# First queries and values after the eleventh feed-forward pair, powers alone on GpSimd, folded weights one pair sooner

## The chip, the cores and the metric

The kernel runs on one core of one Trainium2 chip. The metric is the device time of one execution in microseconds, taken as the median of several runs of the same program.

## The reference, cut to what matters

The input x has 4 batches of 1024 tokens with 128 channels (4096 tokens, 32 tiles of 128). One layer adds an attention branch and a feed-forward branch to x, both fed by the same normalised xn:

```python
xn = layernorm(x)                                    # no weights
# attention branch
Wm = W_attn + (lora_attn_A @ lora_attn_B).reshape(W_attn.shape)      # 384 x 128
xa = xn @ Wm.T
xa = (xa - mean(xa)) * rsqrt(var(xa) + 1e-5) * bn_gamma + bn_beta    # over all 4096 tokens
q, k, v = split(xa, 3)
att = softmax(causal(q @ k.T / sqrt(128)))
y = (att @ v) @ W_proj.T @ (W_proj + lora_proj_A @ lora_proj_B).T
# feed-forward branch, 128 -> 512 -> 128, weights quantised to -1, 0, 1
h = gelu(xn @ absmean(W_fc).T)
h = layernorm(h) * ln_w + ln_b
z = h @ absmean(ffn_W_proj).T
out = x + y + z
```

## The kernel before, in words

Every engine runs its own list of instructions in order, written out by hand, and waits on semaphores for the others. Operands of TensorE are mostly float16 pairs: an upper half and a lower half (the remainder), so a product is three products of halves.

The work goes through three stages. In the first, VectorE takes the statistics of the 32 tiles of x, GpSimd raises variances to the power -1/2 (`ln_norm`), ScalarE and GpSimd normalise, TensorE transposes the tiles and sums the Gram matrix of xn, and the weights are quantised. The batch norm needs only this Gram matrix: `norm_sums` (VectorE) forms variance and mean of each output channel from it, and GpSimd turns them into a scale and an offset for each channel (tile `bn`, 128 x 11 x 3: column 0 the mean square, 1 the mean, 5 the root, 6 the scale, 8 the offset, 9 and 10 products for the queries).

The second stage is the feed-forward branch in 16 pairs of tiles (`ffn` 0 to 15). A pair goes: up products on TensorE (`ffn_up`, L857 and L858, four of 512 columns), GELU and upper half on ScalarE (`gelu` L441, `g_high` L449), statistics on VectorE (`f_stats` L628 and L632), lower half on GpSimd (`split_low` L348, two arrays of 128 x 1024), two DMA transposes from the SP queue (`transposed` L279), down products on TensorE (`ffn_down` L913, L914, L918, 24 of 128 columns), and the addition into x on VectorE (`ffn_finish` L640). The list STREAM sets the order of the steps on all engines; the back part of pair k - 5 (AHEAD = 5) follows the front part of pair k. `ffn_finish(m)` also needs the inverse deviation `f_rs` of its group of four pairs (8 tiles): `inverse_std` on GpSimd after `split_low` of pairs 3, 7, 11 and 15, three operations (L355 to L357). TensorE's down product m waits until finish m - 2 has freed its bank. The GELU of pair m waits until the lower half and the statistics of pair m - 4 are done.

Within this stage the weights of the attention branch are prepared:

- GpSimd, after `split_low(4)`: nine small operations on `bn` (L384 to L393), the batch-norm power among them.
- ScalarE, ahead of pair 8: `scaled_weights` (L496, L497).
- TensorE, after down product 3 (in the step of pair 8): `folded_weights` (L933 to L939) into bank 5, which folds keys into queries (M = Wq' Wk) and both projections into the values (U).
- VectorE: `weight_maxima` (L696 to L700) at the end of step 8, which writes `m_diag`; TensorE in step 9, after the up products: `maxima_across` (L945), which spreads the maxima over the partitions; VectorE ahead of step 9's statistics: `weight_scales` (L706 to L717); ScalarE ahead of pair 10: `split_weights`, upper halves and bias; VectorE ahead of step 10's statistics: `weights_low` (L722, L724), lower halves.

Then `("qu", g)` computes queries (L951 to L953) and values (L959 to L961) for four tiles; ScalarE and VectorE split them (`q_high`, `u_high`, `q_low` L730, `u_low` L735). In the third stage 19 attention units (`att`) of up to eight key tiles follow: scores (L973 to L976), row maximum (L745, L749), exponentials (L527), lower half (L348), transposes, product with the values (L997, L998, L1006), finish (L759, L764).

PSUM has eight banks. Banks 6 and 7 take the results of the back parts. Banks 0 to 5 form a ring of three slots of two banks from the first query step on: every entry of STREAM takes the next slot, and `slot_free` makes TensorE wait until the entry three places earlier has been read. The first query step takes the slot of the weight preparation (banks 4 and 5), so it waits for both lower halves of `weights_low` and for the biases:

```python
else:
    pe.wait_ge(m_split, 3)
    pe.wait_ge(bias_done, GT + 2)
```

## Time and profile before

| what | value |
|---|---|
| median of 2 runs | 139.4 us (139.19 to 139.62) |
| the profiled execution | 138.04 us, its span 136.2 us |
| TensorE (PE) busy | 123.0 us, 90% |
| VectorE (DVE) busy | 108.1 us, 79% |
| ScalarE (ACT) busy | 111.5 us, 82% |
| GpSimd (POOL) busy | 110.4 us, 81% |
| chain that ended last, by engine | PE 56%, POOL 15%, DVE 10%, issue 7%, ACT 5%, DMA 2% |

Times of the trace count from the span's start. The shares are means over all three stages. Matmuls are pipelined and overlap in the records, so that the duration of one (0.38 us for 512 columns) is longer than the step from one to the next (0.22 us); the distance between starts shows what they cost.

### The profile page before, as it was taken

Reading aid. Unit: us, or ns where it says so; the run is one execution under the profiler, and the core shown is the slowest. Engines: PE = TensorE matmul, PEld = TensorE weight load, DVE = VectorE, ACT = ScalarE, POOL = GpSimd, SP = SyncE. Lnnn points to the kernel's source line nnn. Section 1 sums busy time; section 2 is a strip of 40 time slices with the busy share of each in tenths; the row PEclk is TensorE's granted clock in tenths of the full one; section 3 lists DMA queues with packets and bytes.
Section 4 is the critical chain, followed back from the end, with each engine's and each line's share of the span. In section 5 each row is a group of like instructions: output and inputs, shape, how many; then the busy total and the mean of one; then the engine's idle time right before and its main releaser. Section 6 shows DMA issues by size and latency. Waiting matters only on the chain.

```text
span 136.2 us, 3846 instructions
## 1 busy us (share of the span) xinstructions
PE 123.0 (90%) x1377; PEld 98.9 (73%) x1377; DVE 108.1 (79%) x368; ACT 111.5 (82%) x182; POOL 110.4 (81%) x106
## 2 busy tenths in 40 slices
PE   5959988893999899999999999999999699999980
PEld 5859766670879667777788878877687568878870
DVE  0788999999695779998998499499597786895652
ACT  4079899989887699999959998998969978999500
POOL 4396749999989999999999986979994979699400
PEclk9977999999999999999999999999999999999999
DMA  4997004299954899999999999899999999999525
GB/s 136 274 302 273 0 5 77 47 171 189 177 114 82 165 146 217 187 144 194 188 121 228 192 126 196 174 132 210 191 116 243 233 144 219 229 172 217 135 77 154
DMA packets 76418, 22.47 MB, mean 165 GB/s; under 512 B 67888, under 2 KB 76080, under 8 KB 76400
## 3 DMA queue, kind: packets, MB, share of 16 engines
q1 hardware_dynamic: 75504, 21.64, 90.3%
q10 hardware_dynamic: 896, 0.59, 1.5%
q8 instruction: 11, 0.18, 0.5%
q14 instruction: 7, 0.06, 0.2%
HBM read 3.35 MB, written 2.10 MB: 40 GB/s over the span
## 4 chain that ended last, share of the span: by engine, by line
PE 56%; POOL 15%; DVE 10%; issue 7%; ACT 5%; DMA 2%; POOLq 1%; DVEq 0%; ACTq 0%
POOL e_split L348 8%; PE banks L973 5%; PE banks L975 5%; PE banks L974 5%; PE banks L913 4%; PE banks L918 4%; PE banks L914 4%; PE banks L997 4%; PE banks L1006 4%; PE banks L998 3%; PE banks L828 3%; DMA x_sb<-x_dram 2%; PE banks L825 2%; DVE nmax L745 2%; PE banks L858 2%
## 5 line engine op out<-in xcount | busy, mean ns | idle before, releaser
L348 POOL TENSOR_TENSOR e_split<-e,e_split 128x1024 f16<-128x1024 f32 (+1 forms) x35 | 72.3, 2077 | 7.6 <-ACT e L527 7.1
L745 DVE TENSOR_REDUCE nmax<-banks 128x1 f32<-128x1024 f32 (+7 forms) x32 | 23.0, 752 | 9.3 <-PE banks L976 9.2
L527 ACT ACTIVATE e_split<-banks,nbias,amax 128x1024 f16<-128x1024 f32 (+7 forms) x32 | 25.4, 840 | 5.9 <-DVE nbias L749 5.9
L527 ACT ACTIVATE e<-banks,nbias,amax 128x1024 f32<-128x1024 f32 (+7 forms) x32 | 25.4, 846 | 0.0
L628 DVE BATCH_NORM_STATS2 fst<-e 128x6 f32<-128x512 f32 x32 | 20.5, 681 | 1.7 <-ACT e L441 1.6
L997 PE MATMUL banks<-u_hi,eT 128*128 128x129 f16 x144 | 19.6, 220 | 0.6 <-DVE x_sb L764 0.3
L913 PE MATMUL banks<-w_hi,eT 128*128 128x128 f16 x128 | 17.7, 219 | 2.5 <-POOL w_lo L372 2.5
L998 PE MATMUL banks<-u_lo,eT 128*128 128x128 f16 x144 | 19.6, 219 | 0.0
L441 ACT ACTIVATE e<-banks 128x512 f32<-128x512 f32 x32 | 17.3, 598 | 1.2 <-PE banks L858 1.1
L914 PE MATMUL banks<-w_lo,eT 128*128 128x128 f16 x128 | 17.7, 219 | 0.0
L449 ACT ACTIVATE e_split<-e 128x1024 f16<-128x1024 f32 x16 | 17.0, 1061 | 0.4
L973 PE MATMUL banks<-xT_hi,qT_hi 128*128 128x512 f16 (+3 forms) x48 | 15.6, 326 | 1.1 <-DVE qT_lo L730 1.1
L913 PEld LDWEIGHTS banks<-w_hi,eT 128*128 128x128 f16 x128 | 12.5, 98 | 4.7 <-issue 3.0
L974 PE MATMUL banks<-xT_lo,qT_hi 128*128 128x512 f16 (+3 forms) x48 | 15.6, 326 | 0.0
L975 PE MATMUL banks<-xT_hi,qT_lo 128*128 128x512 f16 (+3 forms) x48 | 15.4, 326 | 0.0
L997 PEld LDWEIGHTS banks<-u_hi,eT 128*128 128x128 f16 x144 | 14.0, 98 | 1.7 <-DVE x_sb L764 0.5
L998 PEld LDWEIGHTS banks<-u_lo,eT 128*128 128x128 f16 x144 | 14.1, 98 | 0.0
L1006 PE MATMUL banks<-u_hi,eT 128*128 128x129 f16 x144 | 13.4, 220 | 0.0
L914 PEld LDWEIGHTS banks<-w_lo,eT 128*128 128x128 f16 x128 | 12.5, 98 | 1.1
L427 ACT ACTIVATE xn_ring<-x_sb,ln_nb,ln_r 128x128 f32<-128x128 f32 x21 | 9.0, 490 | 5.1 <-POOL ln_nb L320 5.1
L318 POOL TENSOR_TENSOR ln_r<-ln_arg,neg_half 128x4 f32<-128x4 f32 (+1 forms) x6 | 7.3, 1222 | 6.6 <-DVE ln_arg L608 5.2
L857 PE MATMUL banks<-wq_fc,xT_hi 128*128 128x512 f16 x32 | 12.2, 380 | 0.3 <-ACT e L441 0.3
(160 smaller groups left out, 305.6 us busy)
## 6 DMA issues: line engine op xcount, KB each, us to landing
out_dram<-x_sb SPq DMA_DIRECT2D x6, 256.0 KB, 2.6
x_sb<-x_dram SPq DMA_DIRECT2D x4, 256.0 KB, 4.4
x_sb<-x_dram SPq DMA_DIRECT2D x2, 512.0 KB, 6.8
eT<-e_split SPq DMA_TRANSPOSE x64, 3.4
w_sb<-w_dram SPq DMA_DIRECT2D x1, 775.0 KB, 8.0
w_sb<-w_dram SPq DMA_DIRECT2D x1, 256.0 KB, 5.1
lora_sb<-lora_dram ACTq DMA_DIRECT2D x1, 192.0 KB, 3.9
out_dram<-x_sb ACTq DMA_DIRECT2D x1, 192.0 KB, 2.1
```

Source lines behind the costliest of these rows:

```text
L348: nc.gpsimd.tensor_tensor(e_split[:, buf, 1, 0:width(k)], e32[:, buf, 0:width(k)], e_split[:, buf, 0, 0:width(k)], ALU.subtract).then_inc( ...
L527: last = nc.scalar.activation(to[:, P * first:P * (first + i + 1)], scores_of(a, first, i + 1), ACT.Exp, bias=nbias[:, a % S_BUFS, s:s + 1 ...
L628: nc.vector.bn_stats(fst[:, n, :], e32[:, m % E_BUFS, H * t:H * (t + 1)]).then_inc(fst_done, 1)
L745: seq.mark(nc.vector.tensor_reduce(nmax[:, k % S_BUFS, s:s + 1], scores_of(k, first, i + 1), axis=AXX, op=ALU.max, negate=True))
L913: mm(to, eT[:, buf, 0, HC * t + c, :], w_hi[:, c, :], start=(c == 0), stop=False)
L914: mm(to, eT[:, buf, 0, HC * t + c, :], w_lo[:, c, :], start=False, stop=False)
L973: mm(to, qT_hi[:, query], xT_hi[:, keys], start=opens, stop=False, skip_group_check=True)
L974: mm(to, qT_hi[:, query], xT_lo[:, keys], start=False, stop=False, skip_group_check=True)
L975: mm(to, qT_lo[:, query], xT_hi[:, keys], start=False, stop=hi < end, skip_group_check=True)
L997: mm(to, eT[:, buf, 0, first + j, :], u_hi[:, n, 0:SUM_COL], start=(j == 0), stop=False)
L998: mm(to[:, 0:C], eT[:, buf, 0, first + j, :], u_lo[:, n, :], start=False, stop=False)
L1006: last = mm(to, eT[:, buf, 1, first + j, :], u_hi[:, n, 0:SUM_COL], start=False, stop=(j == i))
```

## The change

The order of steps: the first queries follow pair 10 instead of pair 11, the query steps alternate with pairs 11 to 14 instead of 12 to 15, and pair 15 follows pair 14 directly. The ring starts at pair 11 and runs through its slots backwards, so that pair 11 still gets banks 2 and 3. The preparation of the weights up to the maxima is one pair sooner: `scaled_weights` ahead of pair 7 instead of 8, `folded_weights` in step 7 instead of 8, `weight_maxima` at the beginning of step 8 instead of its end. `maxima_across`, `weight_scales`, `split_weights` and `weights_low` keep their places.

GpSimd keeps only the powers: one operation in `inverse_std`, and the batch-norm power after the subtraction of pair 3 and the first `inverse_std` instead of after the subtraction of pair 4. VectorE takes the rest: one operation at the end of every fourth `f_stats`, five at the end of `norm_sums`, and the new function `norm_scales` (seven operations on one column each) after the back part of step 5. The factor of `f_rs` goes inside the power as the square of its inverse (`ffn_scale[:, 2:3]`, one more operation in `lnw_scales`), so its floor is 1e-18 instead of 1e-30. The mean is kept with the opposite sign.

```diff
--- before.py
+++ after.py
@@ -58,12 +58,13 @@
 XT_BANKS = [5, 6]
 UP_BANKS = 4
 PREP_BANK = 5
-STREAM = ([("ffn", k) for k in range(5, 12)]
-          + [("qu", 0), ("ffn", 12), ("qu", 1), ("ffn", 13), ("qu", 2), ("ffn", 14), ("qu", 3), ("ffn", 15)]
+STREAM = ([("ffn", k) for k in range(5, 11)]
+          + [("qu", 0), ("ffn", 11), ("qu", 1), ("ffn", 12), ("qu", 2), ("ffn", 13), ("qu", 3), ("ffn", 14), ("ffn", 15)]
           + [("att", 0), ("att", 1), ("att", 2), ("qu", 4), ("att", 3), ("att", 4), ("att", 5), ("qu", 5), ("att", 6), ("att", 7),
              ("att", 8), ("qu", 6), ("att", 9), ("att", 10), ("att", 11), ("qu", 7)]
           + [("att", a) for a in range(12, NU)])
 RING_FROM = STREAM.index(("qu", 0))
+FIRST_RING = 11
 RING_AT = {item: at - RING_FROM for at, item in enumerate(STREAM)}
 STORES = {3: [(4, 4)], 4: [(0, 4)], 7: [(8, 4)], 8: [(12, 4)], 12: [(20, 4)], 16: [(16, 4)], 18: [(24, 2)]}
 ACT_STORES = {17: [(26, 3), (30, 2)], 18: [(29, 1)]}
@@ -117,7 +118,7 @@
         lnw_diag = sb("lnw_diag", [P, P])
         m_diag = sb("m_diag", [P, 2, P])
         lnw_s = sb("lnw_s", [P, HC])
-        ffn_scale = sb("ffn_scale", [P, 2])
+        ffn_scale = sb("ffn_scale", [P, 3])
         wm = sb("wm", [P, 3, C])
         wmT = sb("wmT", [P, 3 * C])
         woT = sb("woT", [P, C])
@@ -141,7 +142,6 @@
         fst = sb("fst", [P, NT, 6])
         f_mv = sb("f_mv", [P, NT, 2])
         f_arg = sb("f_arg", [P, NT])
-        f_r = sb("f_r", [P, NT])
         f_rs = sb("f_rs", [P, NT])
         qT_hi = sb("qT_hi", [P, TOKENS], F16)
         qT_lo = sb("qT_lo", [P, TOKENS], F16)
@@ -178,10 +178,10 @@
         lnw_spread, lnw_all, lnw_done = sem("lnw_spread"), sem("lnw_all"), sem("lnw_done")
         wln_done, wsum_done, wcentred_done, whi_done, wlo_done = (
             sem("wln_done"), sem("wsum_done"), sem("wcentred_done"), sem("whi_done"), sem("wlo_done"))
-        h_done, gelu_done, fst_done, fmv_done, fr_done, ffin_done = (
-            sem("h_done"), sem("gelu_done"), sem("fst_done"), sem("fmv_done"), sem("fr_done"), sem("ffin_done"))
-        gram_cp, bn_z, bn_sums, bn_w, m_mm = (
-            sem("gram_cp"), sem("bn_z"), sem("bn_sums"), sem("bn_w"), sem("m_mm"))
+        h_done, gelu_done, fst_done, fmv_done, farg_done, fr_done, ffin_done = (
+            sem("h_done"), sem("gelu_done"), sem("fst_done"), sem("fmv_done"), sem("farg_done"), sem("fr_done"), sem("ffin_done"))
+        gram_cp, bn_z, bn_sums, bn_root, bn_w, m_mm = (
+            sem("gram_cp"), sem("bn_z"), sem("bn_sums"), sem("bn_root"), sem("bn_w"), sem("m_mm"))
         m_spread, m_all, m_scale, m_split, bias_done = (
             sem("m_spread"), sem("m_all"), sem("m_scale"), sem("m_split"), sem("bias_done"))
         q_mm, qhi_done, qlo_done = sem("q_mm"), sem("qhi_done"), sem("qlo_done")
@@ -233,7 +233,7 @@
 
         def slot_of(kind, n):
 
-            return (RING_AT[(kind, n)] + S_BUFS - 1) % S_BUFS
+            return (S_BUFS - 1 - RING_AT[(kind, n)]) % S_BUFS
 
         def scores_of(k, first, count):
 
@@ -250,7 +250,7 @@
 
         def up_bank(n):
 
-            if n // 2 >= 12:
+            if n // 2 >= FIRST_RING:
                 return 2 * slot_of("ffn", n // 2) + n % 2
             return n % 2 if n < 8 else n % UP_BANKS
 
@@ -351,10 +351,8 @@
             def inverse_std(half):
 
                 at = slice(2 * GT * half, 2 * GT * (half + 1))
-                pool.wait_ge(fmv_done, 2 * GT * (half + 1))
-                seq.link(nc.gpsimd.tensor_scalar(f_arg[:, at], f_mv[:, at, 1], LN_EPS, None, ALU.add))
-                seq.link(nc.gpsimd.tensor_tensor(f_r[:, at], f_arg[:, at], neg_half[:, 0:2 * GT], ALU.pow))
-                nc.gpsimd.tensor_scalar(f_rs[:, at], f_r[:, at], ffn_scale[:, 0:1], None, ALU.mult).then_inc(fr_done, 1)
+                pool.wait_ge(farg_done, half + 1)
+                nc.gpsimd.tensor_tensor(f_rs[:, at], f_arg[:, at], neg_half[:, 0:2 * GT], ALU.pow).then_inc(fr_done, 1)
 
             def bias_add(g):
 
@@ -377,21 +375,10 @@
                     pool.wait_ge(wq_pf_done, 1)
                     pool.wait_ge(lnw_done, 1)
                     nc.gpsimd.tensor_tensor(w_ln[:], wq_pf[:], lnw_s[:].unsqueeze(2).broadcast_to([P, HC, C]), ALU.mult).then_inc(wln_done, 1)
-                if k == 4:
-
-                    pool.wait_ge(w_in, 16)
+                if k == 3:
+
                     pool.wait_ge(bn_sums, 4)
-                    seq.link(nc.gpsimd.tensor_tensor(bn[:, 2, :], bn[:, 1, :], bn[:, 1, :], ALU.mult))
-                    seq.link(nc.gpsimd.tensor_tensor(bn[:, 3, :], bn[:, 0, :], bn[:, 2, :], ALU.subtract))
-                    seq.link(nc.gpsimd.tensor_scalar(bn[:, 4, :], bn[:, 3, :], 0.0, BN_EPS, ALU.max, ALU.add))
-                    seq.mark(nc.gpsimd.tensor_tensor(bn[:, 5, :], bn[:, 4, :], neg_half[:, 0:3], ALU.pow))
-                    seq.settle()
-                    seq.link(nc.gpsimd.tensor_tensor(bn[:, 6, :], gamma_c, bn[:, 5, :], ALU.mult))
-                    seq.link(nc.gpsimd.tensor_tensor(bn[:, 7, :], bn[:, 1, :], bn[:, 6, :], ALU.mult))
-                    seq.link(nc.gpsimd.tensor_tensor(bn[:, 8, :], beta_c, bn[:, 7, :], ALU.subtract))
-                    seq.mark(nc.gpsimd.tensor_tensor(bn[:, 9, 0:1], bn[:, 6, 0:1], bn[:, 6, 1:2], ALU.mult))
-                    nc.gpsimd.tensor_tensor(bn[:, 10, 0:1], bn[:, 8, 0:1], bn[:, 6, 1:2], ALU.mult).then_inc(bn_w, 1)
-                    seq.settle()
+                    nc.gpsimd.tensor_tensor(bn[:, 5, :], bn[:, 4, :], neg_half[:, 0:3], ALU.pow).then_inc(bn_root, 1)
                 if k == 9:
                     nc.gpsimd.affine_select(out=ident_bf[:], in_=ident_bf[:], compare_op=ALU.not_equal, fill=1.0,
                                             base=0, pattern=[[-1, P]], channel_multiplier=1).then_inc(consts, 1)
@@ -542,7 +529,7 @@
                 elif kind == "att":
                     exps(k)
                 else:
-                    if k == 8:
+                    if k == 7:
                         scaled_weights()
                     if k == 10:
                         split_weights()
@@ -614,8 +601,9 @@
 
                 dve.wait_ge(lnw_all, 1)
                 seq.link(nc.vector.tensor_reduce(lnw_abs[:, 1:2], banks[:, 2, 0:P], axis=AXX, op=ALU.max))
-                seq.link(nc.vector.tensor_scalar(ffn_scale[:, 0:1], lnw_abs[:, 1:2], 1.0 / ZS, 1e-30, ALU.mult, ALU.max))
+                seq.link(nc.vector.tensor_scalar(ffn_scale[:, 0:1], lnw_abs[:, 1:2], 1.0 / ZS, 1e-18, ALU.mult, ALU.max))
                 seq.link(nc.vector.reciprocal(ffn_scale[:, 1:2], ffn_scale[:, 0:1]))
+                seq.mark(nc.vector.tensor_scalar(ffn_scale[:, 2:3], ffn_scale[:, 1:2], ffn_scale[:, 1:2], None, ALU.mult))
                 for c in range(HC):
                     last = nc.vector.tensor_scalar(lnw_s[:, c:c + 1], lnw_c[:, c:c + 1], ffn_scale[:, 1:2], None, ALU.mult)
                 last.then_inc(lnw_done, 1)
@@ -630,6 +618,12 @@
                     n = 2 * m + t
                     dve.wait_ge(fst_done, n + 1)
                     nc.vector.bn_aggr(f_mv[:, n, :], fst[:, n, :]).then_inc(fmv_done, 1)
+                if m % 4 == 3:
+                    at = slice(2 * m - 6, 2 * m + 2)
+                    seq.settle()
+                    dve.wait_ge(fmv_done, 2 * m + 2)
+                    nc.vector.tensor_scalar(f_arg[:, at], f_mv[:, at, 1], LN_EPS, ffn_scale[:, 2:3],
+                                            ALU.add, ALU.mult).then_inc(farg_done, 1)
 
             def ffn_finish(m):
 
@@ -686,7 +680,29 @@
                     nc.vector.tensor_tensor_reduce(out=bn_prod[:, j, :], in0=zb[:, j, 0:C], in1=wm[:, j, :],
                                                    scale=1.0 / (XS * XS * TOKENS), scalar=0.0, op0=ALU.mult, op1=ALU.add,
                                                    accum_out=bn[:, 0, j:j + 1]).then_inc(bn_sums, 1)
-                nc.vector.tensor_scalar(bn[:, 1, :], zb[:, :, C], 1.0 / (XS * TOKENS), None, ALU.mult).then_inc(bn_sums, 1)
+                seq.mark(nc.vector.tensor_scalar(bn[:, 1, :], zb[:, :, C], -1.0 / (XS * TOKENS), None, ALU.mult))
+                seq.settle()
+                dve.wait_ge(bn_sums, 3)
+                for j in range(3):
+                    seq.mark(nc.vector.tensor_scalar(bn[:, 2, j:j + 1], bn[:, 1, j:j + 1], bn[:, 1, j:j + 1], bn[:, 0, j:j + 1],
+                                                     ALU.mult, ALU.subtract))
+                seq.settle()
+                seq.link(nc.vector.tensor_scalar(bn[:, 3, :], bn[:, 2, :], 0.0, BN_EPS, ALU.min, ALU.subtract))
+                nc.vector.tensor_scalar(bn[:, 4, :], bn[:, 3, :], -1.0, None, ALU.mult).then_inc(bn_sums, 1)
+
+            def norm_scales():
+
+                dve.wait_ge(w_in, 16)
+                dve.wait_ge(bn_root, 1)
+                for j in range(3):
+                    seq.mark(nc.vector.tensor_scalar(bn[:, 6, j:j + 1], gamma_c[:, j:j + 1], bn[:, 5, j:j + 1], None, ALU.mult))
+                seq.settle()
+                for j in (0, 2):
+                    seq.mark(nc.vector.tensor_scalar(bn[:, 8, j:j + 1], bn[:, 1, j:j + 1], bn[:, 6, j:j + 1], beta_c[:, j:j + 1],
+                                                     ALU.mult, ALU.add))
+                seq.mark(nc.vector.tensor_scalar(bn[:, 9, 0:1], bn[:, 6, 0:1], bn[:, 6, 1:2], None, ALU.mult))
+                seq.settle()
+                nc.vector.tensor_scalar(bn[:, 10, 0:1], bn[:, 8, 0:1], bn[:, 6, 1:2], None, ALU.mult).then_inc(bn_w, 1)
 
             m_ps, u_ps = banks[:, PREP_BANK, 0:C + 1], banks[:, PREP_BANK, C + 1:2 * C + 1]
 
@@ -788,10 +804,12 @@
                         weight_scales()
                     if k == 10:
                         weights_low()
+                    if k == 8:
+                        weight_maxima()
                     f_stats(k)
                     back(k - AHEAD)
-                    if k == 8:
-                        weight_maxima()
+                    if k == 5:
+                        norm_scales()
                 elif kind == "att":
                     row_max(k)
                     if lows is not None:
@@ -846,7 +864,7 @@
             def ffn_up(*tiles):
 
                 for n in tiles:
-                    if n // 2 >= 12:
+                    if n // 2 >= FIRST_RING:
                         slot_free("ffn", n // 2)
                     else:
                         wait(pe, gelu_done, n - 1 if n < 10 else n + 1 - UP_BANKS)
@@ -1028,7 +1046,7 @@
                     if k == 9:
                         maxima_across()
                     back(k - AHEAD)
-                    if k == 8:
+                    if k == 7:
                         folded_weights()
                 elif kind == "att":
                     if k == 0:
```

## Rows read from the trace of the kernel before

**Rows 1.** The page of the profile, busy time in all.

```profile
PE 123.0 (90%) x1377; PEld 98.9 (73%) x1377; DVE 108.1 (79%) x368; ACT 111.5 (82%) x182; POOL 110.4 (81%) x106
```

**Rows 2.** The chain of waits: start, duration, what.

```profile
41.77 0.39 ACT wv_scaled L497
...
45.11 0.62 DVE m_diag L700 x2
45.78 0.70 PE banks L945 x2
...
108.04 0.67 DVE qT_lo L730
```

**Rows 3.** By stretch: length, PE, PEld, DVE, ACT, POOL, granted clock, DMA share, GB/s.

```profile
52.20:66.28 14.08, 14.08 (x176) 10.78 (x173) 13.45 (x37) 13.44 (x22) 13.89 (x12) 1.00 1.16 179
66.28:107.70 41.42, 41.42 (x504) 32.26 (x500) 33.40 (x93) 37.05 (x52) 36.17 (x22) 1.00 1.10 178
```

**Rows 4.** TensorE's timeline: start, duration, instruction, idle before it and releaser.

```profile
34.21 0.22 PE L913 MATMUL banks<-w_hi,eT 128*128 128x128 f16 x1 [2.50 <-POOL w_lo L372]
...
42.21 0.49 PE L933 MATMUL banks<-ident 128*128 128x128 f32 x2
...
44.32 0.38 PE L857 MATMUL banks<-wq_fc,xT_hi 128*128 128x512 f16 x1
...
45.78 0.70 PE L945 MATMUL banks<-m_diag,ones 128*128 128x256 f32 x2 [0.43 <-DVE m_diag L700]
...
47.65 0.38 PE L857 MATMUL banks<-wq_fc,xT_hi 128*128 128x512 f16 x1
...
49.85 0.38 PE L857 MATMUL banks<-wq_fc,xT_hi 128*128 128x512 f16 x1
...
50.85 0.23 PE L913 MATMUL banks<-w_hi,eT 128*128 128x128 f16 x1
...
52.20 0.38 PE L951 MATMUL banks<-xT_hi,m_hi 128*128 128x512 f16 x1
```

**Rows 5.** GpSimd's timeline, 34 to 48 us.

```profile
34.27 1.67 POOL L356 TENSOR_TENSOR f_r<-f_arg,neg_half 128x8 f32<-128x8 f32 x1
36.04 0.31 POOL L357 TENSOR_SCALAR f_rs<-f_r,ffn_scale 128x8 f32<-128x8 f32 x1
...
38.41 0.19 POOL L384 TENSOR_TENSOR bn<-bn 128x3 f32<-128x3 f32 x1
...
39.31 0.89 POOL L387 TENSOR_TENSOR bn<-bn,neg_half 128x3 f32<-128x3 f32 x1
...
41.38 6.31 POOL L348 TENSOR_TENSOR e_split<-e,e_split 128x1024 f16<-128x1024 f32 x3
```

**Rows 6.** VectorE's timeline, 24 to 52 us.

```profile
24.49 0.58 DVE L620 TENSOR_SCALAR lnw_s<-w_sb,ffn_scale 128x1 f32<-128x1 f32 x4
...
33.76 0.16 DVE L689 TENSOR_SCALAR bn<-banks 128x3 f32<-128x3 f32 x1
...
46.51 0.42 DVE L706 TENSOR_REDUCE amax<-banks 128x2 f32<-128x256 f32 x1 [0.79 <-PE banks L945]
...
47.79 1.28 DVE L628 BATCH_NORM_STATS2 fst<-e 128x6 f32<-128x512 f32 x2
...
50.19 0.61 DVE L640 SCALAR_TENSOR_TENSOR x_sb<-banks,f_rs,x_sb 128x128 f32<-128x128 f32 x2 [0.90 <-POOL f_rs L357]
...
50.97 0.34 DVE L724 SCALAR_TENSOR_TENSOR u_lo_w<-banks,amax,u_hi_w 128x128 f16<-128x128 f32 x1
```

**Rows 7.** ScalarE's timeline, around the scaled weights.

```profile
41.46 0.40 ACT L496 ACTIVATE wq_scaled<-wm,bn 128x128 f32<-128x128 f32 x1 [0.90 <-POOL bn L393]
```

**Rows 8.** The transposes: duration in ns, first and last start.

```profile
L279 SPq DMA_TRANSPOSE eT<-e_split x64: 1231/1287/2198, 20.7 to 124.4; - x64
```

**Rows 9.** VectorE and GpSimd side by side, 9 to 10 us.

```profile
9.81 0.17 DVE L608 TENSOR_SCALAR ln_arg<-ln_mv 128x4 f32<-128x4 f32 x1
...
9.26 1.01 POOL L318 TENSOR_TENSOR ln_r<-ln_arg,neg_half 128x4 f32<-128x4 f32 x1
```

## The prediction

> **What bounds the kernel now.** I read the page's totals first. TensorE is busy for 90% of the span, and VectorE, ScalarE and GpSimd for 79 to 82% each [rows 1]. TensorE's granted clock is 1.00 (its level of 2.4 GHz) in the stretches below [rows 3]. So four engines stand close together, and the share alone does not say which of them a change must relieve. The chain of waits does: up to 45.78 us it wanders between GpSimd, ScalarE and VectorE (the batch-norm power, then the scaled weights at 41.77, statistics, and the maxima at 45.11), and from the product of the maxima at 45.78 it stays on TensorE until the lower half of the last queries at 108.04 [rows 2]. The table by stretch confirms this: from the first queries (52.20) to the first scores (66.28) TensorE is busy 14.08 of 14.08 us, and from there to 107.70 41.42 of 41.42 us [rows 3]. The other engines have gaps in both. Behind 107.70 every wait in the chain starts from a score product of TensorE, so it moves with it.
>
> The kernel is therefore a fixed quantity of TensorE work behind the last place where TensorE stands still, and the question is only how many idle microseconds of TensorE lie before 52.20 and whether the change removes them. The TensorE timeline gives them [rows 4]. Work on the down products begins at 34.21, after 2.50 us of waiting for w_lo. From then on a pair costs 2.20 us (47.65 to 49.85): its up products have 4 x 512 columns and its down products 24 x 128, so by columns 0.88 and 1.32 us. The folded weights cost 2.11 (42.21 to 44.32). The product of the maxima is ready at 44.32 + 0.88 = 45.20 but starts at 45.78: 0.58 idle. It holds TensorE until 47.65 - 1.32 = 46.33, so 0.55. Down product 6 starts at 50.85 instead of 49.85 + 0.88 = 50.73: 0.12 idle. With the 0.04 or so at 42.21 (39.95 + 0.88 + 1.32 = 42.15) that is about 0.75 us in all. This is the most that this stage can give.
>
> **Part 1: GpSimd loses small operations.** A group of inverse deviations costs GpSimd 2.4 us (33.95, where w_lo ends, to 36.04 + 0.31), of which the power is 1.67; the addition, the multiplication and their settling go, so 0.7 us a group, four groups. The batch-norm weights cost it 38.41 to 41.38, 3.0 us, of which the power is 0.89: 2.1 us less [rows 5]. In sum 4.9 us of GpSimd's time. Its worth on the path is nothing by itself: after 45.78 GpSimd's results have slack. It matters in one place, the wait of VectorE's finish of pair 4 for the second group of deviations, which holds the finish to 50.19 after 0.90 us idle, and behind it the lower weight halves, done at 50.97 + 0.34 = 51.31 [rows 6]. New times on GpSimd: w_lo ends at 33.95 as before; power 33.95 to 35.62; batch-norm power 35.65 to 36.55; subtractions of 2.13 us (three take 6.31) for pairs 4 to 7 until 45.0; second power until 46.7. Before, it was there just ahead of 50.19, where the finish starts. w_lo, the operation that really gates TensorE at 34.21, is ahead of all this and does not move.
>
> **Part 2: VectorE gets them.** A small operation with immediate constants takes 0.16 us, four with a scalar from memory 0.58 in a row, about 0.45 for three [rows 6]. The form with two scalars from memory is not in the trace; from the rows it lies between 0.12 (the step of those four) and 0.34 (lower halves, 128 columns and two operands), and I take 0.15, since it has one column. At 0.34 the five that are new (norm_sums and norm_scales) would add 1.0 us, and the folding would slip by a few tenths. One more in lnw_scales (0.07 in the row) comes at 24.5, and GpSimd begins w_ln, which waits for lnw_s, when its own subtraction is over (25.2) against 25.14 for the scales: hidden, 0 to 0.05 if not. f_arg is 0.2 us after pairs 3, 7, 11, 15. In norm_sums three operations, then two settled ones: 0.45 + 0.2 + 0.2 and a first wait, 1.0 us, so statistics of pair 5 start near 34.8 instead of just behind the one at 33.76. They end at 36.2; the first finish no longer waits for GpSimd (35.62 against 36.04 + 0.31 = 36.35 before) and starts at 36.2. Then norm_scales waits for the root (36.55) and costs 0.45 + 0.45 + 0.2 and settling, 1.2 us: done at 38.0. Behind it in VectorE's queue stand the statistics of pair 6, at 37.9, some 0.9 us later than before, finish 1, the statistics of pair 7 and f_arg; they are done at 42.0. Who waits for them is TensorE's down products 3 and 4 (42.9 and 45.7, they need finishes 1 and 2 at 39.9 and 42.0) and GpSimd's second power (45.0, needs f_arg at 41.5). That is the cover; without it each microsecond would fall on TensorE. Before, VectorE stood idle ahead of the statistics of pair 8 because ScalarE waited 0.90 us for the batch-norm weights [rows 7]; that gap pays for it.
>
> **Part 3: folded weights one pair sooner.** ScalarE scales the two weights after pair 6 (38.3 to 39.0: 41.46 to 41.77 + 0.39 before, so 0.7 us for the two, then after a wait of 0.90) [rows 2, 7]. TensorE ends down product 2 at 39.95, so the folding need not wait, by 1.0 us. It runs 39.95 to 42.06, then up 8 (42.94), down 3 (44.26), up 9 (45.14). The product of the maxima needs m_diag: VectorE starts the maxima at 42.3, when the folding has landed, and they take 1.1 us (44.6 to 45.11 + 0.62 before) [rows 2], so 43.4. It runs 45.14 to 45.69, 0.64 us sooner than before, with no idle. ScalarE pays: GELU of pair 8 waits for up 8 until about 42.7, and came right behind the scaled weights before. Pairs 9 and 10 are again in step with TensorE, so this costs nothing later.
>
> **Part 4: queries one pair sooner.** Down 4 ends at 47.01, up 10 at 47.89, down 5 at 49.21, and now queries(0) stands there instead of pair 11. It needs the lower weight halves. VectorE: row maxima at 45.14 + 0.73 = 45.87 (0.73 as from 45.78 to 46.51), the scales 1.28 (46.51 to 47.79), so statistics of pair 9 at 47.15; these take 1.28 [rows 6] and their aggregation 0.13 more, so finish 4 starts at 48.56; finish and lower halves together are 1.12 (50.19 to 51.31), done at 49.68. ScalarE's upper halves and biases are done at 48.4 and the second power at 46.7, so neither sets it. TensorE waits 49.21 to about 49.7: **0.5 us new idle**. Before, pair 11 (2.20 us) covered this. Queries and values 1.32 (3.52 for a pair with queries, that is 14.08 / 4, less 2.20), then pair 11: 49.7 + 1.32 + 2.20 = 53.2. Before, the same work was done at 52.20 + 1.32 = 53.52. Gain 0.3 us.
>
> Behind this the ring has the same distances, only its slots run backwards. Each pair-with-queries step takes 3.52 on TensorE against about 3.3 on ScalarE and VectorE; ffn 12 needs the values' lower half (52.8) at 54.5. At the end pairs 14 and 15 follow each other without queries between; ScalarE has a little less than TensorE's 2.20 us for a pair (it kept up with it from 47.65 on), so it ends pair 15 near 67.1, about where it was, and the exponentials of unit 0 still finish some 2.5 us before TensorE wants the slot back. The SP queue has the same 64 transposes, 1.29 us each to issue [rows 8]; a pair's two take 2.6, more than TensorE's 2.20, so the queue falls behind and an earlier start of GpSimd's halves helps it. Pair 6's low part was subtracted by 41.38 + 2 x 2.1 = 45.6 and served a down product at 50.85 [rows 4, 5]; now it is 42.9 for one at about 51.9. Hidden.
>
> **The sum.** 0.64 (maxima sooner) - 0.5 (queries wait) + 0.12 (no wait for finish 4) = about 0.3 us. The profiled execution took 138.04 us (span 136.2 and 1.84 around it), which would become 137.75. The median of the runs, 139.4, lies 1.36 above it; taking the same difference, 139.1.
>
> **Rivals.** (A) The sum, 139.1. (B) The 0.5 us do not appear, because small VectorE operations overlap more than I allow or the finish of pair 4 comes early: the whole 0.75 is gained, 138.6; slack that appears on VectorE before the first row maximum (about 1 us) might bring a few tenths more. For it: the finish loses a wait of 0.90 [rows 6]. Against: row maxima, scales, statistics, finish and lower halves are a chain of 3.8 us from the maxima's product, and TensorE has only 3.5 to 4.1 us of work beside it. (C) The change does not bring the maxima forward: norm_scales is later than 38.0 by more than the 1.6 us of cover, and from there each microsecond is one of TensorE. At 0.6 us over, the 0.64 is gone, about 139.6. Against it: the operations are known and short. (D) Slower: a VectorE operation from memory to memory cannot run while a GpSimd operation does. Then norm_sums' five wait out the first power (34.05 to 35.65), the batch-norm power ends at 37.4, norm_scales meets the subtraction of pair 4 and starts at 39.5, is done at 40.7; scaled weights 41.5 instead of 39.0, folding 1.6 us late, lower halves at 51.3, pair 11 done at 54.85 against 53.52: 1.3 us slower, 140.7. It decides once the folding slips by more than 0.3 us beyond 39.95. The trace speaks against it: VectorE's tensor-scalar of 128x4 at 9.81 took 0.17 us in the middle of a GpSimd power (9.26 to 10.27) [rows 9], and four of 128x1 at 24.49 ran within a subtraction.
>
> The Trainium skill, page "SBUF — State Buffer", section "Who interferes with whom", says that tensor_scalar can enter a two-port mode and that then whichever of VectorE and GpSimd comes second is blocked fully until the other's instruction ends. By that rule rival D's time would hold; the 0.17 us at 9.81 do not agree with it for operands of this size.
>
> **Chances.** A 0.52, B 0.19, C 0.16, D 0.07. About 2% (2.8 us) is what a measurement of this kernel tells from no change, and no case reaches it; what I don't see gets the last 0.06, half on each side. The range: from B with the spread of the runs (0.43 between the two) and its few tenths more, 138.1, to C with the same, 139.9; it leaves out D and part of B.
>
> **What the profile of the changed kernel would show.** TensorE: folding at 39.95 without a wait, the maxima's product near 45.1 with no idle before it, first queries near 49.7 after about 0.5 us idle put down to u_lo_w or m_lo, first scores near 66.0. GpSimd: w_lo at 32.8 as before, second power done near 46.7. VectorE: no waits for f_rs in the first three groups. I am wrong if the folding waits for the scaled weights, if w_lo moves, if the queries' wait is absent or over 1 us, or if TensorE shows a gap between 53 and 107.

## The result and the profile after

The changed kernel takes 140.3 us (median of 24 runs, 139.61 to 142.19); the kernel before, run beside it, 138.78 us (median of 23, 137.6 to 139.98). The ratio is 1.0121, 95% interval 1.0096 to 1.0146: 1.2% slower, 1.5 us by the medians, where 0.3 us faster was forecast. 140.3 also lies above the stated range of 138.1 to 139.9. The difference is smaller than the 2% that the prediction gave as the least a measurement tells from no change, but the interval leaves no change out. The profiled execution took 140.26 us with a span of 138.4. Where this section compares times within the two profiled executions, their spans are 136.2 and 138.4.

The page of the changed kernel, busy time and TensorE's granted clock in 40 slices, against [rows 1]:

```profile
PE 123.8 (90%) x1377; PEld 99.6 (72%) x1377; DVE 114.7 (83%) x385; ACT 111.6 (81%) x182; POOL 106.7 (77%) x90
...
PEclk9968999999599999999999999999999999999998
```

GpSimd lost 3.7 us of busy time; the 4.9 expected also counted the gaps between its operations. VectorE gained 6.6 us for 17 more instructions, 0.39 us each, where the working priced them at 0.12 to 0.2. And one slice near 35 us shows about half the clock. VectorE's time is where the forecast broke; the low clock is a companion that has to be taken out of the comparison before the sum closes.

VectorE's timeline of the changed kernel (start, duration, instruction), against [rows 6]:

```profile
24.50 0.21 DVE L606 TENSOR_SCALAR ffn_scale<-ffn_scale 128x1 f32<-128x1 f32 x1
...
31.88 1.11 DVE L625 TENSOR_SCALAR f_arg<-f_mv,ffn_scale 128x8 f32<-128x8 f32 x1
...
38.06 0.45 DVE L698 TENSOR_SCALAR bn<-w_sb,bn 128x1 f32<-128x1 f32 x3
...
42.80 0.67 DVE L625 TENSOR_SCALAR f_arg<-f_mv,ffn_scale 128x8 f32<-128x8 f32 x1
...
48.66 0.58 DVE L733 TENSOR_TENSOR amax<-m_bias,amax 128x1 f32<-128x1 f32 x1
...
51.33 0.34 DVE L740 SCALAR_TENSOR_TENSOR u_lo_w<-banks,amax,u_hi_w 128x128 f16<-128x128 f32 x1
...
56.37 1.86 DVE L625 TENSOR_SCALAR f_arg<-f_mv,ffn_scale 128x8 f32<-128x8 f32 x1
...
69.77 1.17 DVE L625 TENSOR_SCALAR f_arg<-f_mv,ffn_scale 128x8 f32<-128x8 f32 x1
```

GpSimd's timeline of the same execution, against [rows 5]:

```profile
25.35 1.04 POOL L377 TENSOR_TENSOR w_ln<-wq_pf,lnw_s 128x512 f32<-128x512 f16 x1
...
30.84 2.13 POOL L348 TENSOR_TENSOR e_split<-e,e_split 128x1024 f16<-128x1024 f32 x1 [0.25 <-ACT e_split L436]
...
37.13 8.40 POOL L348 TENSOR_TENSOR e_split<-e,e_split 128x1024 f16<-128x1024 f32 x4
45.48 1.64 POOL L355 TENSOR_TENSOR f_rs<-f_arg,neg_half 128x8 f32<-128x8 f32 x1
47.08 4.23 POOL L348 TENSOR_TENSOR e_split<-e,e_split 128x1024 f16<-128x1024 f32 x2
...
56.07 2.13 POOL L348 TENSOR_TENSOR e_split<-e,e_split 128x1024 f16<-128x1024 f32 x1 [1.48 <-ACT e_split L436]
...
66.63 4.28 POOL L348 TENSOR_TENSOR e_split<-e,e_split 128x1024 f16<-128x1024 f32 x2 [1.39 <-ACT e_split L436]
```

Read the two together. f_arg starts at 31.88 and ends at 32.99, and GpSimd's subtraction ends at 30.84 + 2.13 = 32.97. The one at 56.37 ends at 58.23, the subtraction at 58.20; the one at 69.77 ends at 70.94, the pair of subtractions at 70.91. The one at 42.80 ends at 43.47; four subtractions from 37.13 put a boundary at 37.13 + 3 x 2.10 = 43.4. Each f_arg, of 128 x 8 elements, ends 0.02 to 0.04 us behind an instruction of GpSimd. The three operations on 128x1 at 38.06 took 0.45, as forecast, in the middle of a subtraction.

The chain of waits of the changed kernel (start, duration, what), against [rows 2]:

```profile
47.03 0.45 PE banks L963 x2
47.50 0.44 DVE amax L722
...
48.68 0.56 DVE amax L733
...
51.42 0.26 DVE u_lo_w L740
...
56.43 1.71 issue
...
69.83 1.02 issue
...
77.89 0.39 PE banks L991
```

Before, the chain was on TensorE from 45.78 on. Now it is on VectorE from 47.50 to about 73, and the two pieces called issue (1.71 at 56.43, 1.02 at 69.83) lie inside the third and the fourth f_arg of the timeline above. TensorE's timeline, against [rows 4]:

```profile
46.86 0.59 PE L963 MATMUL banks<-m_diag,ones 128*128 128x256 f32 x2
...
51.73 0.39 PE L969 MATMUL banks<-xT_hi,m_hi 128*128 128x512 f16 x1 [0.73 <-DVE u_lo_w L740]
```

The product of the maxima runs at 46.86, not at 45.14. Its delay is not VectorE's doing: the folding was there at 41.73 instead of 39.95, because TensorE worked at half its clock for most of 34.5 to 38.5. This is the row of that stretch (the 0.59 is the granted clock):

```profile
34.50:38.50 4.00, 4.00 (x35) 2.90 (x33) 3.90 (x21) 2.49 (x4) 3.37 (x3) 0.59 1.14 137
```

In the profile before, the same stretch had 1.00:

```profile
34.50:38.50 4.00, 4.00 (x54) 3.17 (x52) 2.86 (x11) 3.55 (x6) 3.90 (x4) 1.00 1.12 130
```

The clock fell behind the 2.5 us in which TensorE stands still for w_lo, and both kernels have this wait; experiment 1, the kernel before with another order, shows the low clock there too. Two things therefore had to be told apart: what the change costs, and how often an execution meets the low clock.

### The profile page after: what moved, and what is told of

Its sections match the earlier page's. It is cut to its first block, busy times and chain, and to the rows that moved or that the text cites. A ratio compares the mean times of both kernels' runs of the same rounds, so it can differ in the third digit from the quotient of the medians.

```text
span 138.4 us, 3852 instructions
## 1 busy us (share of the span) xinstructions
PE 123.8 (90%) x1377; PEld 99.6 (72%) x1377; DVE 114.7 (83%) x385; ACT 111.6 (81%) x182; POOL 106.7 (77%) x90
## 4 chain that ended last, share of the span: by engine, by line
PE 44%; DVE 25%; issue 8%; POOL 7%; ACT 6%; DMA 6%; SPq 2%; DVEq 0%; ACTq 0%; POOLq 0%
DVE fst L616 6%; PE banks L1015 5%; PE banks L1024 5%; PE banks L991 4%; PE banks L1016 4%; PE banks L993 4%; PE banks L992 4%; DMA eT<-e_split 3%; DVE x_sb L634 3%; DVE ln_st L588 3%; DMA x_sb<-x_dram 3%; DVE qT_lo L746 2%; PE banks L931 2%; PE banks L932 2%; PE banks L936 2%
## 5 line engine op out<-in xcount | busy, mean ns | idle before, releaser
L931 PE MATMUL banks<-w_hi,eT 128*128 128x128 f16 x128 | 18.3, 223 | 2.5 <-POOL w_lo L370 2.5
L932 PE MATMUL banks<-w_lo,eT 128*128 128x128 f16 x128 | 18.3, 223 | 0.0
L875 PE MATMUL banks<-wq_fc,xT_hi 128*128 128x512 f16 x32 | 12.7, 396 | 0.3 <-ACT e L428 0.3
L876 PE MATMUL banks<-wq_fc,xT_lo 128*128 128x512 f16 x32 | 12.6, 395 | 0.0
```

What stands on the lines that cost most here:

```text
L931: mm(to, eT[:, buf, 0, HC * t + c, :], w_hi[:, c, :], start=(c == 0), stop=False)
L932: mm(to, eT[:, buf, 0, HC * t + c, :], w_lo[:, c, :], start=False, stop=False)
```

## The experiments

Experiments 1 to 4, 5 to 8 and 9 to 12 are three series, each on one chip with the kernel before beside it, and a ratio is to the kernel before of the same series. The executions of the kernel before fall in a lower and an upper group, with nearly the same medians on all three chips: 138.26, 138.14 and 138.27 us the lower, 139.33, 139.36 and 139.37 the upper. So times of two series can be compared to about 0.1 us, but how many executions of a short row fall in the upper group moves its median.

**1. The order alone.** The kernel before with the new STREAM, FIRST_RING and the ring backwards.

```diff
-STREAM = ([("ffn", k) for k in range(5, 12)]
-          + [("qu", 0), ("ffn", 12), ("qu", 1), ...
+STREAM = ([("ffn", k) for k in range(5, 11)]
+          + [("qu", 0), ("ffn", 11), ("qu", 1), ...
```

> The kernel before with the new order of steps and the ring backwards, nothing else. Theory 1 (the queries now wait for VectorE's lower weight halves): these are done at 51.3 us as before, TensorE stands at the first queries at 49.85, so it is idle about 1.4 us there, less the 0.12 that it waited ahead of down product 6: 1.3 us slower, ratio about 1.009. Theory 2 (the loss of the change is in the operations moved to VectorE alone): 1.000. Theory 3 (TensorE's clock dip after 35 us is what was lost): 1.000, and the same dip wherever it shows.

Measured: 140.13 us, ratio 1.0087 (1.0056 to 1.0118). The size is theory 1's, but its profile had the low clock too (0.68 from 34.5 to 38.5, and the folding's product with wq_scaled at 43.6 instead of 42.5) and the queries' wait was only 0.31 us there, so this run alone doesn't show the mechanism. Experiment 11 does.

**2. The order back.** The changed kernel with the old STREAM and ring.

> The changed kernel with the old order of steps and the old ring; folded weights stay one pair sooner, GpSimd keeps only the powers. Theory 1: no wait at the first queries (pair 11 covers it), the product of the maxima is bounded by VectorE near 45.2; what stays is the late first row maximum: 0.0 to 0.4 us faster than before, ratio 0.997 to 1.000. Theory 2: still slower, about 1.008 to 1.012, since VectorE's waits for GpSimd are all there.

Measured: 139.81 us, ratio 1.0069 (1.0033 to 1.0104). Theory 1 alone falls: by the ratios, 0.7 of the 1.2% stays with the old order. Theory 2's 1.008 to 1.012 is missed too, from below. The wait has moved to an up product, which needs the values' lower half, which stands in VectorE's queue behind the third f_arg (1.62 us in this run). TensorE, this kernel:

```profile
58.22 0.39 PE L875 MATMUL banks<-wq_fc,xT_hi 128*128 128x512 f16 x1 [0.50 <-DVE u_lo L751]
```

**3. f_arg on GpSimd, the rest as changed.**

```diff
-                pool.wait_ge(farg_done, half + 1)
+                pool.wait_ge(fmv_done, 2 * GT * (half + 1))
+                seq.link(nc.gpsimd.tensor_scalar(f_arg[:, at], f_mv[:, at, 1], LN_EPS, ffn_scale[:, 2:3], ALU.add, ALU.mult))
...
-                if m % 4 == 3:
-                    ...
```

> The changed kernel, only f_arg (add and multiply, 128x8) goes back to GpSimd ahead of its power. If f_arg on VectorE is held by GpSimd's subtraction until that ends (1.11, 0.67, 1.86, 1.17 us against 0.2), VectorE is 1.4 us sooner at the maxima, TensorE sets the maxima's product (45.2), and the lower halves are done near 50.1: about 0.9 us less than the changed kernel at the first queries and 0.3 at the first row maximum, ratio to before 1.002 to 1.005. If f_arg's length is nothing that counts: 1.011 as the change.

Measured: 139.93 us, ratio 1.0046 (1.0002 to 1.0091), inside the first theory's 1.002 to 1.005. This agreement is weak evidence: four of the twelve executions lie at 137.81 to 138.50 and eight at 139.79 to 140.60, so the number depends on how many fall in each group. Experiment 10 repeats it without that. The profiled execution, one of the four, kept the full clock and had a span of 135.7 us, half a microsecond under the kernel before; the first queries ran at 49.30, 0.31 us of wait ahead of them, where the prediction had 49.7 and 0.5.

**4. Both back.** f_arg on GpSimd and the old order.

> Both undone: old order, f_arg on GpSimd; the batch-norm arithmetic stays on VectorE and the folding one pair sooner. Theory 1 and the held f_arg together: TensorE idle only at w_lo, the 0.6 at the maxima and the 0.12 ahead of down product 6 are gone: 0.5 to 0.7 us faster than before, ratio 0.995 to 0.997. If the remaining small operations on VectorE are the loss: 1.000 or above.

Measured: 138.86 us, ratio 0.9953 (0.9908 to 0.9998), inside the expected 0.995 to 0.997. The twelve runs fall in two groups, 137.18 to 137.59 and 138.83 to 139.30, with nothing between. The kernel before has two as well (in this series 137.7 to 138.5 and 138.9 to 139.6, and one at 140.5). The next three test whether the low clock near 35 us makes them.

**5. The kernel before, TensorE kept busy.**

```diff
                     pe.wait_ge(gram_cp, 1)
+                    for _ in range(10):
+                        mm(banks[:, 7, :], xT_hi[:, tokens(0)], wq_fc[:], start=True, stop=True)
                     pe.wait_ge(whi_done, 1)
```

> The kernel before with ten more products of 512 columns (nobody reads them) between the last up products of the first stage and the wait for w_lo, so that TensorE works through most of the 2.5 us that it stood idle. Theory C (TensorE's granted clock falls to 1.2 GHz for some 3.4 us after this idle stretch in a part of the executions, 1.3 to 1.7 us each time): every execution is as the quicker group of before, 137.6 to 138.5, median near 138.0, ratio about 0.992, and clock 1.00 from 34.5 to 40 us. Without theory C (the two groups come from elsewhere): the same spread, ratio 1.000.

Measured: 138.15 us, ratio 0.995 (0.9917 to 0.9984). Ten of twelve runs lie between 137.67 and 138.50, where beside them ten of the 17 runs of the kernel before lie at 138.89 or above; two are at 139.78 and 140.02, against the expectation that none would be. The expected ratio of 0.992 lies at the lower end of the interval. By stretch (length, PE, PEld, DVE, ACT, POOL, clock, DMA, GB/s), this kernel:

```profile
31.00:34.50 3.50, 3.32 (x19) 1.43 (x18) 3.47 (x16) 3.44 (x7) 3.43 (x3) 1.00 1.10 190
34.50:38.50 4.00, 4.00 (x56) 3.17 (x54) 2.86 (x9) 3.70 (x6) 3.88 (x3) 1.00 1.31 121
```

TensorE of this kernel, the first down product and the product of the maxima:

```profile
34.30 0.22 PE L915 MATMUL banks<-w_hi,eT 128*128 128x128 f16 x1 [0.18 <-issue]
...
46.02 0.70 PE L947 MATMUL banks<-m_diag,ones 128*128 128x256 f32 x2 [0.43 <-DVE m_diag L700]
```

**6. The changed kernel, TensorE kept busy** (the same ten products).

> The changed kernel with the same ten products. Theory 1 (VectorE sets the time in the changed kernel, by f_arg held until GpSimd's subtraction ends and by the lower halves that the queries wait for): the clock matters little, 139.4 to 139.9, ratio to before 1.003 to 1.006, and against the kernel before with these products about 1.3% slower. Theory 2 (the change is neutral and only meets the low clock more often): near 138, ratio 0.991.

Measured: 140.08 us, ratio 1.0127 (1.0064 to 1.019); four of six runs at 139.88 to 140.09, two at 141.29 and 141.51. Theory 1 had 139.4 to 139.9 and 1.003 to 1.006, so the kernel came out slower than either theory said; what was missing is the operation shown below. In the profiled execution the low clock is gone (maxima's product at 44.90, near the 45.14 forecast), and the changed kernel is hardly faster for it: VectorE had been setting its time. Against experiment 5 it is 1.9 us slower, with or without the two high runs of each. That is the price of the change without the clock. TensorE, VectorE and GpSimd of this kernel:

```profile
33.76 0.22 PE L933 MATMUL banks<-w_hi,eT 128*128 128x128 f16 x1 [0.19 <-issue]
...
44.90 0.59 PE L965 MATMUL banks<-m_diag,ones 128*128 128x256 f32 x2
...
51.31 0.39 PE L971 MATMUL banks<-xT_hi,m_hi 128*128 128x512 f16 x1 [2.27 <-DVE u_lo_w L740]
...
77.47 0.39 PE L993 MATMUL banks<-xT_hi,qT_hi 128*128 128x512 f16 x1 [0.18 <-ACT e L514]
```

```profile
47.58 1.24 DVE L733 TENSOR_TENSOR amax<-m_bias,amax 128x1 f32<-128x1 f32 x1
```

```profile
45.07 1.64 POOL L355 TENSOR_TENSOR f_rs<-f_arg,neg_half 128x8 f32<-128x8 f32 x1
46.67 4.22 POOL L348 TENSOR_TENSOR e_split<-e,e_split 128x1024 f16<-128x1024 f32 x2
```

TensorE waits 2.27 us at the first queries. And a second kind of operation is held: L733, which the change did not touch, takes 1.24 us here, up to the end of a subtraction (46.67 + 2.11 = 48.78). It has one column, but two inputs from memory. In the kernel before it took 0.20, and began just as a subtraction ended (41.38 + 6.31 = 47.69):

```profile
47.67 0.20 DVE L717 TENSOR_TENSOR amax<-m_bias,amax 128x1 f32<-128x1 f32 x1
```

**7. Both back, TensorE kept busy.**

> The kernel with the old order and f_arg on GpSimd (folding still one pair sooner) with the same ten products. Theory C: all executions as the quicker group of this kernel (137.2 to 137.6), ratio to before 0.988 to 0.990. Otherwise 0.995 as without the products.

Measured: 137.3 us (137.12 to 137.53), ratio 0.9892 (0.9847 to 0.9936). The upper group is gone: all six runs are in the lower one, where experiment 4, the same kernel without the products, had five of twelve. This is the lowest median of all, 1.1% under the kernel before.

**8. Probes.** The kernel before with small operations on VectorE into a tile that nobody reads.

```diff
+                if k in (8, 14):
+                    seq.link(nc.vector.tensor_scalar(out, f_mv[:, 0:8, 1], LN_EPS, 2.0, ALU.add, ALU.mult))
...
+                elif k == 10:
+                    seq.link(nc.vector.tensor_scalar(out[:, 0:1], f_mv[:, 0:1, 1], LN_EPS, 2.0, ALU.add, ALU.mult))
+                elif k == 11:
+                    seq.link(nc.vector.tensor_tensor(out[:, 0:1], f_mv[:, 0:1, 1], f_mv[:, 1:2, 1], ALU.mult))
```

> The kernel before with small operations on VectorE that nobody reads, two for each pair from 8 to 15, most of them beside GpSimd's subtraction of 128x1024. If a memory-to-memory tensor-scalar of several columns waits until a GpSimd subtraction ends: 128x8, 128x4 and 128x3 take from 0.2 up to 2.1 us and end with an instruction of GpSimd, with a constant or with a scalar from memory alike; 128x1 stays at 0.15; a product of two 128x1 columns from memory (two inputs) is held too. If only the form with a scalar from memory is held: the operations with constants stay at 0.17.

It ran once, in 146.63 us, since the probes themselves take VectorE's time; only their durations are used. VectorE's timeline of this kernel, and GpSimd's:

```profile
50.99 1.12 DVE L792 TENSOR_SCALAR probe_out<-f_mv,ffn_scale 128x8 f32<-128x8 f32 x1
...
53.19 0.14 DVE L794 TENSOR_SCALAR probe_out<-f_mv 128x1 f32<-128x1 f32 x1
...
55.52 1.52 DVE L796 TENSOR_TENSOR probe_out<-f_mv 128x1 f32<-128x1 f32 x1
...
60.95 0.16 DVE L798 TENSOR_SCALAR probe_out<-f_mv 128x4 f32<-128x4 f32 x1
...
62.58 1.05 DVE L798 TENSOR_SCALAR probe_out<-f_mv 128x4 f32<-128x4 f32 x1
...
65.44 1.42 DVE L800 TENSOR_SCALAR probe_out<-f_mv 128x3 f32<-128x3 f32 x1
```

```profile
49.95 4.23 POOL L349 TENSOR_TENSOR e_split<-e,e_split 128x1024 f16<-128x1024 f32 x2
...
54.89 4.23 POOL L349 TENSOR_TENSOR e_split<-e,e_split 128x1024 f16<-128x1024 f32 x2
...
59.42 1.67 POOL L357 TENSOR_TENSOR f_r<-f_arg,neg_half 128x8 f32<-128x8 f32 x1
...
61.47 2.13 POOL L349 TENSOR_TENSOR e_split<-e,e_split 128x1024 f16<-128x1024 f32 x1
64.71 2.13 POOL L349 TENSOR_TENSOR e_split<-e,e_split 128x1024 f16<-128x1024 f32 x1 [1.11 <-ACT e_split L450]
```

Of the sixteen probes, the seven on 3, 4 or 8 columns that met a subtraction took 0.62 to 1.42 us and ended with it: 62.58 + 1.05 = 63.63 against 63.60; 65.44 + 1.42 = 66.86 against 66.84. Whether the other operands are constants or a scalar from memory makes no difference (0.62 to 1.12 and 0.68 to 1.12 on 8 columns). One column with one input took 0.14 at 53.19, inside a subtraction; one column with two inputs 1.52 at 55.52. And the row that the prediction rested on repeats: 128x4 at 60.95, while GpSimd's power runs (59.42 to 61.09), takes 0.16 us. The power does not hold VectorE, the subtraction does. The powers here have at most 8 columns and the subtractions 1024, so the probes do not tell whether the kind of operation or its size makes the difference.

**9. The bias column with a scalar.** The changed kernel, the ten products, and L733 with one input.

```diff
-                nc.vector.tensor_tensor(amax[:, 9:10], m_bias[:], amax[:, 6:7], ALU.mult).then_inc(m_split, 1)
+                nc.vector.tensor_scalar(amax[:, 9:10], m_bias[:], amax[:, 6:7], None, ALU.mult).then_inc(m_split, 1)
```

> The changed kernel with the ten extra products, and the one operation of weight_scales with two inputs from memory (128x1, it took 1.24 us with these products, 0.20 before the change) written with m_bias as input and the other column as scalar. If it was held by GpSimd's subtraction: 0.2 us now, the lower halves and the first queries 1.0 us sooner, ratio to before 1.004 to 1.007 where the same kernel without this edit had 1.0127. If the time belongs to the place and not to the two inputs: no difference.

Measured: 139.08 us, ratio 1.001 (0.9977 to 1.0043): 1.0 us less than experiment 6, from one instruction of one column, and the same 1.0 us in the wait at the queries (1.24 instead of 2.27). The ratio came out below the expected 1.004 to 1.007, which was worked out from experiment 6's 1.0127, a ratio raised by that kernel's two high runs: its medians alone give 140.08 / 139.06 = 1.0073. L733 and the queries of this kernel:

```profile
47.96 0.21 DVE L733 TENSOR_SCALAR amax<-m_bias,amax 128x1 f32<-128x1 f32 x1
```

```profile
50.67 0.39 PE L971 MATMUL banks<-xT_hi,m_hi 128*128 128x512 f16 x1 [1.24 <-DVE u_lo_w L740]
```

**10. f_arg on GpSimd, TensorE kept busy,** the new order.

> The changed kernel with f_arg on GpSimd and the ten extra products. The sum of the prediction should hold here, since no operation on VectorE is held: first queries about 0.5 us idle, 0.3 us faster than the kernel before with these products (138.15), so 137.8 to 138.3, ratio to before 0.993. If the other moved operations cost: above 0.998.

Measured: 137.79 us, ratio 0.9907 (0.9876 to 0.9938), against experiment 5 0.36 us faster (0.31 against its ten lower runs, 138.10): about the forecast's 0.3. The wait at the queries is 0.31 us, at 49.53:

```profile
49.53 0.39 PE L966 MATMUL banks<-xT_hi,m_hi 128*128 128x512 f16 x1 [0.31 <-DVE u_lo_w L735]
```

This kernel still has the operation with two inputs from memory that was L733 (here L728). Without f_arg ahead of it, VectorE reaches it while GpSimd runs its power, and it takes 0.16 us:

```profile
46.88 0.16 DVE L728 TENSOR_TENSOR amax<-m_bias,amax 128x1 f32<-128x1 f32 x1
```

```profile
45.63 1.64 POOL L356 TENSOR_TENSOR f_rs<-f_arg,neg_half 128x8 f32<-128x8 f32 x1
```

So the power does not hold this form either, and it was f_arg that moved the operation into a subtraction.

**11. The order alone, TensorE kept busy.**

> The kernel before with the new order alone and the ten extra products. The clock no longer mixes in, so the wait for the lower halves shows by itself: TensorE idle about 1.4 us at the first queries, 1.3 us slower than the kernel before with these products: 139.4, ratio to before 1.002 to 1.005. Against it: below 138.6.

Measured: 139.3 us, ratio 1.004 (1.0009 to 1.0072), 1.15 us above experiment 5, where the wait of 1.35 less the 0.12 ahead of down product 6 makes 1.23. The new order costs this by itself, because it takes away the cover of pair 11; the earlier folding and the lighter GpSimd were to pay for it:

```profile
51.16 0.39 PE L953 MATMUL banks<-xT_hi,m_hi 128*128 128x512 f16 x1 [1.35 <-DVE u_lo_w L724]
```

**12. Lower halves earlier.** The new order, f_arg on GpSimd, the bias column with a scalar, the ten products, and `weights_low` right behind the statistics of pair 9.

```diff
-                    if k == 10:
-                        weights_low()
...
                     f_stats(k)
+                    if k == 9:
+                        weights_low()
```

> The changed order with f_arg on GpSimd, the bias column with a scalar, the ten extra products, and the lower weight halves right behind the statistics of pair 9 instead of behind finish 4. No idle at the first queries. If only TensorE's idle time counts, the place of the queries is worth nothing by itself: 137.2 to 137.6, the same as the kernel with the old order (137.3), ratio to before 0.988 to 0.991. If the new order brings more (earlier last queries): below 137.

Measured: 137.46 us, ratio 0.9896 (0.9851 to 0.994). No wait at the queries (48.84), and 0.16 us from the median of experiment 7, with the two rows of times overlapping. Within that spread the place of the queries is worth nothing by itself; only TensorE's idle time counts.

## Why the prediction was wrong, point by point

**The frame held.** TensorE's work is fixed, and the difference is its idle time. Experiment 6 against 5, from each kernel's first down product (33.76 and 34.30, which differ by what happened earlier): the maxima's product is sooner by 0.58 us (forecast 0.64), the wait ahead of down product 6 is gone (0.12), the queries wait 2.27 (forecast 0.5), and the late first row maximum leaves a gap of 0.35 in the scores near 77 (forecast none). -0.58 - 0.12 + 2.27 + 0.35 = 1.92. From the first down product to the end the two profiled executions differ by 104.24 - 102.20 = 2.04 us, and the medians by 1.93.

**Part 1 and the direction of parts 3 and 4 held.** w_lo's place, the folding without a wait, and the maxima sooner are there once the clock is level. That pair 11 had covered the lower halves, and that the queries would now wait for them, held as a mechanism; its size was 2.27 instead of 0.5 (0.73 in the profile with the low clock, where TensorE arrives later).

**The step that failed is the price of f_arg in part 2, "f_arg is 0.2 us after pairs 3, 7, 11, 15", and with it the dismissal of rival D.** It took 1.11, 0.67, 1.86 and 1.17 us. Experiment 10, which takes f_arg alone from VectorE, brings the wait at the queries from 2.27 to 0.31 us, leaves no gap near 77 and gives back 2.29 us (140.08 to 137.79): with f_arg gone the prediction's gain of 0.3 us is about there. About half of it, 1.03 us, went by way of L733 (experiment 9 with f_arg in place: 1.24 left). L733 was not counted at all, being old; but the held f_arg moved VectorE's list against GpSimd's, and an operation that used to begin at the end of a subtraction now began in the middle of one. The rest, 1.24 - 0.31 = 0.93, is the delay by the first two f_arg itself. Of the other moved operations the form with two scalars, priced at 0.15, took 0.46 for two in the changed kernel's profile; the folding was not late for it.

**Rival D had the right mechanism for the wrong operations.** It held up all the moved ones; in fact the three-column ones of norm_sums met nothing here (in experiment 3 a power), and the one-column ones with one input are not held. Its place was the folding, which was on time; the true places are the lower halves, the third f_arg and the first row maximum. It got 0.07 on the strength of one row: VectorE's 0.17 us at 9.81 [rows 9]. That row was beside a power, and the moved operations were to run beside subtractions, an operation of another kind. The other evidence, four operations at 24.49 within a subtraction, was of one column, where f_arg has eight. Neither row was of the case in question, and the forecast said "for operands of this size" where it should have said "beside this instruction". The Trainium skill, page "SBUF — State Buffer", section "Who interferes with whom", names both kinds: tensor_scalar, which can enter a two-port mode, and a VectorE instruction with two inputs from SBUF beside a GpSimd instruction that reads SBUF. Beside the subtraction the probes agree with both (0.62 to 1.42 us, and 1.52). Beside the power, to which the page's rule would apply as well, they do not: 0.16, 0.17 and 0.23 us for tensor-scalars, 0.16 for the one with two inputs. There the measurement decides, and that is how one row could seem to speak against a rule that holds beside the subtraction.

**One more operation in lnw_scales was not hidden.** It took 0.14 us in the row and w_ln began at 25.35 against 25.23; "0 to 0.05" was half of it or less. This is about 0.1 us on the path, in one pair of profiled executions.

**What was not considered: the clock.** The forecast took the profiled execution of before, which had kept the full clock behind the wait for w_lo, for the kernel. It is one of the lower group. The 139.4 that the absolute forecast started from was the median of two executions, both of the upper group; the 1.36 us "above it" is the distance between the groups, and the median of 23 is 138.78. Beside the experiments 52 of 77 executions of before lie in the upper group, 1.1 us higher. The changed kernel loses little to the low clock (140.3 against 140.08 with the products), because TensorE waits for VectorE later anyway: its six executions with a mean granted clock of 0.971 to 0.974 took 139.94 to 140.41 us, its seven with 1.00 took 139.61 to 140.59. So the measured 1.2% is the change's 1.9 us less what the kernel before itself loses to the clock in its upper group.

That the low clock makes most of the upper group is shown by experiment 7 against 4 (six of six runs in the lower group against five of twelve), and the clocks of the single executions agree: of the 77 of before, the 13 with a mean of 0.974 to 0.976 are all in the upper group, and of the 16 with 0.995 or more 14 are in the lower. In between the mean says little, because an early low stretch can lower it as well; the profiled execution of before had one, at 138.04 us:

```profile
PEclk9977999999999999999999999999999999999999
```

Some high executions have another cause, which stays open: 138.88 and 140.50 of before, 139.06 of experiment 4 and the two high ones of experiment 5 had a mean clock of 0.995 or more. It also stays open why one execution meets the low clock and the next does not.

## What to carry to other kernels

Before moving small operations from one engine to another, ask what the receiving engine shares with the one that stays busy, and look in the trace for a row with the same shape, the same operands and the same neighbour; a row that matches in two of the three does not settle it. After any change of an engine's list, the old operations with two inputs from memory meet other neighbours, so they have to be priced again: here one of one column cost 1.0 us, and writing it with a scalar gave it back. Where the times of a kernel fall in two groups, find the group of the profiled execution before taking its durations for the median.

## What the runs showed of the hardware

A VectorE operation waits to the end of GpSimd's running subtraction of 128x1024 (2.13 us) when it is a tensor-scalar from memory to memory on 3, 4 or 8 columns (0.62 to 1.86 us, by where in the subtraction it starts, instead of 0.16 to 0.23), or when it has two inputs from memory even on one column (1.24 and 1.52 instead of 0.20); on one column with one input it doesn't (0.14). Beside GpSimd's power of 128x4 or 128x8 neither form is held (0.16 to 0.23 for tensor-scalars, 0.16 for one column with two inputs); whether a larger power would hold them is not shown. TensorE's granted clock, at 2.4 GHz before, fell to 1.2 GHz for part of 34.5 to 38.5 us (0.59 on average) in some executions, behind a stretch in which it had stood idle for 2.5 us; with ten products in that stretch the profiled executions showed 1.00 there, and the fastest kernel's times narrowed from 137.18 to 139.30 (12 runs) down to 137.12 to 137.53 (6 runs).
